# Projection stores moved from ScalarE to GpSimd, a contiguous Wo, and the first row steps of the feed-forward respread

### What does this kernel compute?

```python
xn = layernorm(x)                                  # x: 4 x 2048 x 2048
# recurrent branch
ssm = xn @ Wx                                      # B, C (128 each), delta_bias (32)
gate = sigmoid(xn @ Wg + bg)
delta = softplus(delta_bias[..., None] + B[..., None, :])
h_t = exp(delta_t * A) * h_(t-1) + delta_t**2      # scan over the tokens
y = einsum('blhn,bln->blh', hs, C)
s = ((y[..., None] + xn_heads * Dp) * gate) @ Wo
# feed-forward branch: each linear normalises the row by its rms, rounds it to int8
# levels by its largest entry, and multiplies by sign(w) * mean(|w|)
h = gelu(bit_linear(xn, w1, b1))                   # 2048 -> 8192
g = silu(bit_linear(h, w2, b2))                    # 8192 -> 2048
out = x + s * g
```

### What was edited?

The store of each projection group is no longer issued by ScalarE behind its eviction; GpSimd issues it, in a fixed order between its Wo loads and its `row_power` steps. Wo lies in HBM as eight blocks of 128 x 4096, so that each partition reads one contiguous run of 16 KB instead of 16 runs of 1 KB. The first two chunks of b1 are loaded when the 15th block of the first linear is done, and no longer after its last group. The row steps beside the first gate pieces are respread, and ScalarE evicts one projection group after each gelu instead of two after every second.

```diff
-    Wo_hbm = dram("Wo", [D, D], F32)
+    Wo_hbm = dram("Wo", [8, 128, 16 * 256], F32)
-    ROW_DVE = [0] + [2 * c for c in range(1, 16)]
-    ROW_ACT = [0, 1, 3, 6, 8, 8, 10, 14, 18, 20, 22, 24, 24, 28, 32, 36]
+    ROW_DVE = [0, 1, 2, 4, 7, 10] + [2 * c for c in range(6, 16)]
+    ROW_ACT = [0, 1, 2, 3, 6, 8, 10, 14, 18, 20, 22, 24, 24, 28, 32, 36]
-    WO_GELU = {(3, 1): (5, 6), (3, 3): (7, 8), (4, 1): (14, 15), (4, 3): (16, 17), (5, 1): (23, 24), (5, 3): (25, 26)}
+    WO_GELU = {(3, 0): (5,), (3, 1): (6,), (3, 2): (7,), (3, 3): (8,), (4, 0): (14,), (4, 1): (15,), (4, 2): (16,),
+               (4, 3): (17,), (5, 0): (23,), (5, 1): (24,), (5, 2): (25,), (5, 3): (26,)}
@@ sync
+            e.wait_ge(f1_done, BLOCK_END[14])
+            b1_load(0)
+            b1_load(1)
             e.wait_ge(f1_done, 128)
...
-                    if t == 0:
-                        e.dma_start(out=b1B[:, c * 2048:(c + 1) * 2048],
-                                    in_=b1B_hbm[:, c * 2048:(c + 1) * 2048]).then_inc(row_in[c], 16)
-                    else:
+                    if t == 0 and c >= 2:
+                        b1_load(c)
+                    if t >= 1:
                         e.wait_ge(q2_done, 8 * (t - 1) + 2 * c + 2)
@@ scalar, wo_evict(u)
                 e.activation(out=sev[u % 3][:], in_=wo_bank(u), func=AF.Copy).then_inc(sev_done, 1)
-                e.wait_ge(sev_done, u + 1)
-                p, t = u // 4, 2 * (u % 4)
-                e.dma_start(out=s_hbm[...], in_=sev[u % 3]...).then_inc(s_out[u % 3], 16)
@@ gpsimd
-                e.dma_start(out=wo_place(p).rearrange("p (k c) -> p k c", k=16),
-                            in_=Wo_hbm[:, p * 256:(p + 1) * 256].rearrange("(k p) c -> p k c", p=128)
-                            ).then_inc(wo_in[p % 2], 16)
+                e.dma_start(out=wo_place(p)[:], in_=Wo_hbm[p]).then_inc(wo_in[p % 2], 16)
+            def s_store(u):
+                p, t = u // 4, 2 * (u % 4)
+                e.wait_ge(sev_done, u + 1)
+                e.dma_start(out=s_hbm[...], in_=sev[u % 3]...).then_inc(s_out[u % 3], 16)
             wo_load(2)
             wo_load(3)
             row_power(2)
+            stores 0 to 4
             wo_load(4)
+            stores 5 to 8
             row_power(3)
+            stores 9 to 12
             wo_load(5)
+            stores 13 to 17
             row_power(4)
+            stores 18, 19
             wo_load(6)
+            stores 20 to 22
             wo_load(7)
-            for t in range(5, 8):
-                row_power(t)
+            stores 23 to 26
+            row_power(5)
+            stores 27 to 31
+            row_power(6)
+            row_power(7)
```

More of the change, by code:

```diff
@@ L382, in _, with b1_load @@
                 e.dma_start(out=w1f[i % 3][:], in_=w1_hbm[q]).then_inc(w1_in[i % 3], 16)
+            def b1_load(c):
+                e.dma_start(out=b1B[:, c * 2048:(c + 1) * 2048], in_=b1B_hbm[:, c * 2048:(c + 1) * 2048]).then_inc(row_in[c], 16)
+            e.wait_ge(f1_done, BLOCK_END[14])
+            b1_load(0)
+            b1_load(1)
             e.wait_ge(f1_done, 128)
@@ L595, in wo_evict @@
                 e.activation(out=sev[u % 3][:], in_=wo_bank(u), func=AF.Copy).then_inc(sev_done, 1)
-                e.wait_ge(sev_done, u + 1)
-                p, t = u // 4, 2 * (u % 4)
-                e.dma_start(out=s_hbm[8 * (p // 2) + t:8 * (p // 2) + t + 2, :, 256 * (p % 2):256 * (p % 2) + 256
-                                      ].rearrange("t p c -> p t c"),
-                            in_=sev[u % 3].rearrange("p (t c) -> p t c", t=2)).then_inc(s_out[u % 3], 16)
             def gelu(t, c):
@@ L1263, in wo_load @@
                     e.wait_ge(wo_in[p % 2], 16 * (p // 2))
-                e.dma_start(out=wo_place(p).rearrange("p (k c) -> p k c", k=16),
-                            in_=Wo_hbm[:, p * 256:(p + 1) * 256].rearrange("(k p) c -> p k c", p=128)
-                            ).then_inc(wo_in[p % 2], 16)
+                e.dma_start(out=wo_place(p)[:], in_=Wo_hbm[p]).then_inc(wo_in[p % 2], 16)
+            def s_store(u):
+                p, t = u // 4, 2 * (u % 4)
+                e.wait_ge(sev_done, u + 1)
+                e.dma_start(out=s_hbm[8 * (p // 2) + t:8 * (p // 2) + t + 2, :, 256 * (p % 2):256 * (p % 2) + 256
+                                      ].rearrange("t p c -> p t c"),
+                            in_=sev[u % 3].rearrange("p (t c) -> p t c", t=2)).then_inc(s_out[u % 3], 16)
             def row_power(t):
@@ L1288, in _ @@
             row_power(2)
+            for u in range(0, 5):
+                s_store(u)
             wo_load(4)
+            for u in range(5, 9):
+                s_store(u)
             row_power(3)
+            for u in range(9, 13):
+                s_store(u)
             wo_load(5)
+            for u in range(13, 18):
+                s_store(u)
             row_power(4)
+            for u in range(18, 20):
+                s_store(u)
             wo_load(6)
+            for u in range(20, 23):
+                s_store(u)
             wo_load(7)
-            for t in range(5, 8):
-                row_power(t)
+            for u in range(23, 27):
+                s_store(u)
+            row_power(5)
+            for u in range(27, 32):
+                s_store(u)
+            row_power(6)
+            row_power(7)
             def spill(db):
@@ L1334, in host_inputs @@
     bg = np.asarray(full["L0_attn_bg"], np.float32)
-    Wo = np.ascontiguousarray(np.asarray(full["L0_attn_Wo"], np.float32))
+    Wo = np.ascontiguousarray(np.asarray(full["L0_attn_Wo"], np.float32).reshape(16, 128, 8, 256).transpose(2, 1, 0, 3)
+                              ).reshape(8, 128, 16 * 256)
     A = np.asarray(full["L0_attn_A"], np.float32)
```

### What did one profiled run look like?

One profiled execution on the slowest core, in us unless ns is written; L12 is line 12 of the kernel. 1 busy time (PEld: TensorE's weight loads), 2 busy tenths in 40 slices (PEclk: granted clock), 3 DMA queues, 4 the chain that ended last, 5 costly groups with the idle time before them and its releaser, 6 DMA issues.

```text
span 1555.3 us, 20035 instructions; the slowest of 8 cores (1543.5 to 1555.3 us)
## 1 busy us (share of the span) xinstructions
PE 1346.5 (87%) x6978; PEld 650.2 (42%) x6978; DVE 997.6 (64%) x886; ACT 855.0 (55%) x746; POOL 73.5 (5%) x112
## 2 busy tenths in 40 slices
PE   2799899999999999997999878239999999999706
PEld 1344454443333333342448766224444444444302
DVE  6852557269999999936888655785335455402335
ACT  5642446269999989826657675893232232223231
POOL 1110001000000000001100010000010010010000
PEclk9899999999999999998999998559999999999958
DMA  9966567346655556489658675446457676579998
GB/s 307 332 221 204 209 214 271 98 147 205 209 186 203 194 187 213 122 203 189 170 143 196 171 167 159 135 177 230 152 184 283 221 266 247 216 193 307 286 247 253
DMA packets 109810, 323.40 MB, mean 208 GB/s; under 512 B 9600, under 2 KB 34176, under 8 KB 86480
## 3 DMA queue, kind: packets, MB, share of 16 engines
q1 hardware_dynamic: 56496, 224.41, 43.9%
q0 software_dynamic: 25280, 55.65, 15.5%
q10 hardware_dynamic: 27936, 42.07, 7.4%
HBM read 283.56 MB, written 56.62 MB: 219 GB/s over the span
## 4 chain that ended last, share of the span: by engine, by line
PE 50%; DMA 15%; issue 14%; DVE 10%; ACT 8%; SPq 2%; ACTq 1%; POOL 0%; DVEq 0%; POOLq 0%
PE pm L1188 21%; PE pm L1017 12%; DMA zb<-S2sc 6%; PE pm L1101 5%; DVE d L821 4%; PE pm L1086 3%; DMA row<-S1sc 2%; PE pm L1167 2%; PE pm L1064 2%; DMA w1f<-w1blk 1%; PE pm L1125 1%; DMA WoB<-Wo 1%; DMA S1sc<-ev 1%; DVE d L829 1%; DVE ev L721 1%
## 5 line engine op out<-in xcount | busy, mean ns | idle before, releaser
L1188 PE MATMUL pm<-sg,k2T 128*128 128x512 bf16 x2048 | 447.6, 382 | 45.3 <-ACT sg L688 43.9
L1017 PE MATMUL pm<-sl,k1T 128*128 128x512 bf16 x2048 | 465.1, 383 | 17.6 <-ACT k1T L519 17.6
L1188 PEld LDWEIGHTS pm<-sg,k2T 128*128 128x128 bf16 x2048 | 201.3, 98 | 291.2 <-issue 53.3
L1017 PEld LDWEIGHTS pm<-sl,k1T 128*128 128x128 bf16 x2048 | 195.4, 99 | 284.5 <-issue 68.8
L688 ACT ACTIVATE sg<-w2f 128x2048 bf16<-128x2048 f32 x62 | 118.2, 1907 | 237.0 <-PE pm L1188 223.3
L952 DVE TENSOR_REDUCE aw<-w2f 128x1 f32<-128x2048 f32 x64 | 145.7, 2285 | 141.7 <-DMA w2f<-w2blk 141.7
L466 ACT ACTIVATE sl<-w1f 128x2048 bf16<-128x2048 f32 x64 | 121.6, 1900 | 16.6 <-DMA w1f<-w1blk 9.4
L1167 PE MATMUL pm<-WoB,yfB 128*128 128x256 bf16 x1024 | 119.3, 280 | 12.3 <-DMA WoB<-Wo 9.2
L1101 PE MATMUL pm<-xnT_ow,WgB 128*128 128x512 bf16 x512 | 116.2, 385 | 1.2 <-DVE yfB L935 1.2
L1167 PEld LDWEIGHTS pm<-WoB,yfB 128*128 128x128 bf16 x1024 | 102.5, 101 | 27.5 <-issue 13.2
L714 DVE TENSOR_REDUCE aw<-w1f 128x1 f32<-128x2048 f32 x48 | 108.7, 2265 | 0.1
(11 more groups left out here) (110 smaller groups left out, 1252.9 us busy)
## 6 DMA issues: line engine op xcount, KB each, us to landing
w1f<-w1blk SPq DMA_DIRECT2D x80, 1024.0 KB, 5.5
w2f<-w2blk SPq DMA_DIRECT2D x64, 1024.0 KB, 6.0
S1sc<-ev ACTq DMA_DIRECT2D x128, 256.0 KB, 3.5
row<-S1sc SPq DMA_DIRECT2D x32, 1024.0 KB, 8.0
w2f<-w2blk POOLq DMA_DIRECT2D x16, 1024.0 KB, 10.3
xt<-x_sh POOLq DMA_DIRECT2D x8, 1024.0 KB, 6.4
WgB<-Wg POOLq DMA_DIRECT2D x16, 512.0 KB, 6.5
WoB<-Wo POOLq DMA_DIRECT2D x8, 1024.0 KB, 17.1
```

What stands on the lines that cost most here:

```text
L1017: m = e.matmul(bank(n % 4), k1T[:, k * TOWN + t * 128:k * TOWN + (t + 1) * 128], sl_of(ib)[:, k * 512:(k + 1) * 512], start=(k == 0), stop ...
L1188: m = e.matmul(bank(t), k2T[t][:, ic * 128:(ic + 1) * 128], sg2[q % 4][:, c * 512:(c + 1) * 512], start=(ic == 0), stop=(ic == 63))
```

### What were the times without the change?

| what | us |
|---|---|
| median time of three runs | 1562.19 |
| the profiled execution | 1556.84 |
| its span, slowest core | 1555.3 |
| gate on TensorE, first to last piece | 673.5 to about 815 |
| rows 2 to 7 and the Wo projection | about 818 to 1051 |
| TensorE waiting in that stretch: for rounded rows / for Wo | 54.0 / 9.2 |
| ScalarE waiting in it for transposes | 36.4 |
| ScalarE busy in it with projection evictions, 32 | 18.9 |
| second linear begins | 1051.0 |

### What was predicted before the run?

It took b1 and row 0 loads, then TensorE, then rows 2 to 7 through VectorE and ScalarE as bounds. About 28 us gained less about 12 for slower stores left 16 to 17: 1545 us, range 1533 to 1558.

### Did it help?

Slower: a run takes 0.76% more time than it did.

The changed kernel takes 1575.97 us (median of 17 runs) against 1562.77 us of the kernel before (17 runs beside it): ratio 1.0076, 95% interval 1.0059 to 1.0094. It is slower. So the ratio is taken from the runs, and the profiles are used for where the time lies.

What follows compares the result with a forecast made beforehand.

Steps and rivals of the forecast that it cites:

- the price of a stall on the store buffers: Behind the gate, GpSimd's slower stores make three buffers bind in rows 2, 3 and 5: about 12 us lost together.
- the gain of 28 us: Gate gap, ScalarE's store issues and Wo loads together: about 28 us gained, before the cost of slower stores.
- row 3's four evictions: Row 3, first store also behind the fifth Wo load: three buffers bind, 4 to 6 us lost.
- 7.2 us by the prediction's own figure: Landing time of a GpSimd store, against 3.1 us for ScalarE's of the same size.
- whole, and so does the end: After rows 2 to 7, the second linear and the end move up by the full net gain, 16 to 17 us.
- Gate, 8 to 9 us forecast: In the gate, TensorE's idle 9.47 us comes nearly all back through earlier b1 loads and later row steps: 8 to 9 us.
- Wo, 7 to 9 us forecast: Behind the gate, one Wo load holds the chain for 20.30 us; contiguous runs gain another 7 to 9 us.
- the 10 us that the prediction took for a load in contiguous runs: Wo loads behind the gate: estimated 10 us in contiguous runs, against a median of 17.1.
- ScalarE's issues, 11 to 12 us forecast: Behind the gate, each store costs ScalarE 0.52 us; 22 of 32 counted on its chain, 11 to 12 us gained.
- The way named for a slower result: GpSimd's order stalls ScalarE some 10 us in each of rows 2 to 5, about 1574 us; chance of slower 0.08.

### Why was the prediction wrong?

I forecast 1545 us, faster by 17; the changed kernel is slower by 0.76% (12 us of 1563). Two steps of the prediction failed: the price of a stall on the store buffers, which made the kernel slower than before, and the gain of 28 us, which hardly reached the end even without that stall.

**The cause of the loss is one store that GpSimd could not issue.** ScalarE copies each projection group into one of three buffers (an eviction), and the group's store frees the buffer. GpSimd works through its instructions in order, and the change put the stores of evictions 5 to 8 behind the fifth Wo load. That load waits until TensorE has done twelve projection groups. In the trace GpSimd stands there for 14.77 us with a finished eviction behind it; the store then lands 9.48 us after its issue, and ScalarE, which needs that buffer for eviction 8, idles for 16.67 us between a gelu and the squares of row 3. All eight cores show it (16.7 to 18.2 us), and row 3 takes 54.5 us instead of 40.2. With these four stores moved ahead of that Wo load, and nothing else altered, the kernel takes 1562.3 us, ratio 1.0009 (0.9982 to 1.0036) against 1.0076 (1.0059 to 1.0094): the loss is gone. With all stores back on ScalarE and the rest kept, the ratio is 1.0004 (0.9971 to 1.0037).

The Trainium skill ("DMA: Bandwidth & Descriptors", Anatomy of one DMA — SWDGE (gpsimd) path) says that transfer engines wait for no semaphore: the wait is served by the sequencer that issues, before the transfer starts. The trace agrees: the 14.77 us stand on GpSimd ahead of the load, and the three stores behind it go out from 866.29 us in one burst.

**The first step that failed** is the price of this stall. The prediction named the place, row 3's four evictions "whose first store also stands behind the fifth Wo load", and took 4 to 6 us for it, without showing from what. It left out that the Wo load itself has a wait in front of it, which the code shows (`wo_done` of 12) and the trace of before priced. There, evictions 5 and 8 and the fifth Wo load (timelines of ScalarE and of GpSimd):

```profile
856.28 0.58 ACT L595 ACTIVATE sev<-pm 128x512 f32<-128x512 f32 x1
...
863.39 0.60 ACT L595 ACTIVATE sev<-pm 128x512 f32<-128x512 f32 x1 [0.60 <-ACT sev L595]
...
868.12 1.18 POOL L1264 DMA_DIRECT2D WoB<-Wo  x1 [33.83 <-PE pm L1167]
```

Eviction 5 was over before 857 us, and a store behind that load would have gone out 11 us later. Those 11 us and the landing, 7.2 us by the prediction's own figure, should have been set against the 7 us between evictions 5 and 8, which is what three buffers give: some 11 us, twice what was taken. Measured: 17.5 us on the mean of the cores.

**The second step that failed** is that the gains move the second linear up "whole, and so does the end". With the stores in the good order, and so without this stall, the second linear starts 2.7 us earlier than before and the time is the same (1.0009). The prediction had 28 us of gains:
- Gate, 8 to 9 us forecast: the gap of 9.47 us on TensorE is gone, the gate is 4.6 us shorter. With the early bias loads and the respread row steps alone it is 5.1 us shorter, but the rows are 4.2 us longer and the ratio is 1.003 (0.9992 to 1.0068): no gain in time.
- Wo, 7 to 9 us forecast: the 10 us that the prediction took for a load in contiguous runs came from no row; a load lands in 11.8 us instead of 17.1, and TensorE's wait for Wo falls from 8.5 to 4.8 us on the mean. Alone, the contiguous Wo is a loss, ratio 1.0077 (1.0049 to 1.0105), since its first two loads delay a chunk of row 0 to 36.4 us and the gate grows by 9.3 us.
- ScalarE's issues, 11 to 12 us forecast: with the stores in a good order on GpSimd the stretch behind the gate is 235.0 us, with the stores on ScalarE 237.3: 2.3 us. With three quarters of the row loads left out on both sides it is 5.8 us.

**What took gains back** behind the gate is in part waiting for row loads, to which the prediction gave no price. VectorE's waits for them are 20.6 us before, and 28 to 29 us with the early bias loads and the respread row steps alone, with the stores back on ScalarE, and with the stores in good order on GpSimd: some 8 us more. With the stores in good order row 3 takes 3.1 us less than before and row 4 takes 6.2 us more, 48.0 in place of 41.8, with VectorE waiting 14.4 us for its chunks in place of 3.1. When three quarters of the row bytes are left out, the waits fall to 0.6 us with the stores on GpSimd and to 5.2 with the stores on ScalarE, row 4 takes 38.5 and 40.4 us, and the stretch shortens by 18.6 and 15.1 us (ratios 0.9847 and 0.9947). In these kernels an engine that gets ahead of the one row buffer's loads waits for them.

**What stays open.** The second linear takes 488.3 us before and 488.2 after on the mean, but 491 to 504 us in the profiles of the six other kernels. The difference lies in TensorE's waits for the signs of its weights, which ScalarE makes, nearly all in its last 100 us: 40.3 and 39.7 us in the first two, 42.9 to 53.6 in the others, while the rest is 448 to 450 us in all eight. Each is a single profile, those of before and after lie 6 and 11 us below the medians of their runs, and no run separates a cause; it may be part of why an earlier start does not show in the time. The eviction of one group after each gelu was not run alone, and the kernel before was not run with small row loads.

**Forecast right:** that the gate's gap goes, and that the stalls on the three store buffers are the cost to fear. The way named for a slower result, some 10 us in each of rows 2 to 5 and 1574 us, had the time nearly right by luck: the loss was one stall of 17.5 us in row 3 and not 40 us in four rows, and the gain against it was not the 28 us of the sum.

### What carries over to other kernels?

Before moving a transfer to another engine's queue, write down that engine's order and set beside each instruction the moment at which its own wait ends. Here, what stood behind a wait for slow work was held with it, and so was the buffer that it should have freed. A store that frees one of three buffers belongs ahead of a load that waits for TensorE, even when the load is the larger job. And price freed engine time by the wait that comes next, here in part the row loads, not by the sum of what is removed.

### What did the runs show that I had not expected?

- The layout of one operand changed the speed of another's loads. With Wo in 16 KB runs, and nothing else altered, GpSimd's queue moves the same 55.65 MB in 9,920 packets instead of 25,280, and on the slowest core a chunk of row 0 beside it lands in up to 36.4 us instead of 24.1. The Trainium skill ("DMA: Bandwidth & Descriptors", Queues, rings and completion order) says that a transfer engine goes around its queues packet by packet. If its packets are those that the profile counts, larger ones on one queue would leave less for another, and the two numbers fit that; no run shows that this is the reason.
- Two parts of the change that bring nothing, or a loss, alone belong together: the contiguous Wo costs 9.3 us in the gate without the early bias loads and the respread row steps, and hardly anything there with them (135.2 us with all parts on, 134.7 with these alone).
- The issue of a Wo load takes GpSimd 0.56 us with contiguous runs and 1.18 us with runs of 1 KB (medians); a store takes GpSimd 0.72 us where it took ScalarE 0.37.
